# One weighted-sum group per graph, behind the next graph's first transpose, and keys projected in two separate halves

**Profiler page.** How to read it: one execution, slowest core, us unless ns; L and a number is a source line. 1 busy time by engine, 2 the same in 40 slices (tenths; PEclk the granted TensorE clock), 3 DMA queues, 4 the chain that set the end, 5 groups by cost and what they waited for, 6 DMA issues and landing times.

```text
span 1376.2 us, 39819 instructions
## 1 busy us (share of the span) xinstructions
PE 1291.6 (94%) x11768; PEld 1088.3 (79%) x11768; DVE 1039.1 (76%) x3841; ACT 1054.4 (77%) x3187; POOL 588.0 (43%) x912
## 2 busy tenths in 40 slices
PE   5999969999999999999679999699999999999994
PEld 4888858888888888888479888588888888888883
DVE  5788847787787877877569998477877878778774
ACT  3444448888888888888458777488888888888884
POOL 3555513444454454444323333134444544544444
PEclk9999989999999999999989999799999999999998
DMA  4333210010001001000022222100100010010000
GB/s 142 103 112 113 100 62 25 32 48 31 30 34 42 30 30 46 30 30 31 31 76 98 102 107 91 39 25 32 48 31 30 36 40 30 30 46 30 30 31 24
DMA packets 50731, 71.66 MB, mean 52 GB/s; under 512 B 6000, under 2 KB 26096, under 8 KB 50672
## 3 DMA queue, kind: packets, MB, share of 16 engines
q1 hardware_dynamic: 50672, 70.93, 14.4%
HBM read 12.20 MB, written 8.39 MB: 15 GB/s over the span
## 4 chain that ended last, share of the span: by engine, by line
PE 82%; DVE 8%; issue 5%; DMA 1%; ACT 1%; POOL 1%; DVEq 1%; SPq 0%; POOLq 0%; ACTq 0%
PE ps L236 37%; PE ps L727 19%; PE ps L714 10%; PE ps L742 9%; PE ps L400 3%; PE ps L757 2%; DVE probs L1124 1%; DVE stats L431 1%; DVE probs_t L1133 1%; PE ps L1050 1%; DVE probs_t L1179 1%; DMA x_res<-y_out 1%; PE ps L286 0%; DMA x_res<-in_L_gnn_Wo 0%; DVE mean_var L439 0%
## 5 line engine op out<-in xcount | busy, mean ns | idle before, releaser
L843 ACT ACTIVATE probs<-probs,neg_max 128x256 f32<-128x256 f32 x1024 | 509.5, 502 | 44.2 <-DVE neg_max L917 44.1
L917 DVE CUSTOM_DVE_ANT_0 probs<-ps,mask 128x256 f32<-128x256 f32 x1024 | 367.8, 416 | 23.7 <-PE ps L714 23.7
L727 PE MATMUL ps<-ident,probs 128*128 128x128 f32 x2048 | 322.5, 280 | 11.9 <-DVE probs_t L925 6.6
L727 PEld LDWEIGHTS ps<-ident,probs 128*128 128x128 f32 x2048 | 225.7, 141 | 108.7 <-issue 64.6
L647 POOL TENSOR_SCALAR recip_rep<-recip,defined 128x256 f32<-128x256 f32 x128 | 59.6, 476 | 380.4 <-DVE recip L930 380.4
L851 ACT ACTIVATE probs_t<-ps 128x512 f32<-128x512 f32 x256 | 153.1, 598 | 84.1 <-PE ps L727 84.1
L843 ACT ACTIVATION_READ_ACCUMULATOR probs<-probs,neg_max 128x1 f32 x1024 | 197.4, 193 | 0.0
L925 DVE COPY probs_t<-ps 128x512 f32<-128x512 f32 x256 | 175.5, 686 | 10.4 <-PE ps L727 8.0
L413 DVE TENSOR_TENSOR xt_l<-ps,xt_h 128x512 fp32r<-128x512 f32 x96 | 66.0, 688 | 143.8 <-ACT xt_h L408 143.7
L714 PE MATMUL ps<-k_sb,q_sb 32*128 32x256 f32 x2048 | 148.5, 404 | 17.1 <-issue 17.1
L458 POOL TENSOR_SCALAR y_out<-y_sb,mean_var,rstd 128x256 f32<-128x256 f32 x128 | 155.3, 1218 | 16.8 <-POOL rstd L450 16.8
(11 more groups left out here) (181 smaller groups left out, 3391.4 us busy)
## 6 DMA issues: line engine op xcount, KB each, us to landing
x_res<-y_out SPq DMA_DIRECT2D x96, 256.0 KB, 2.3
x_in<-x_res SPq DMA_DIRECT2D x96, 256.0 KB, 2.3
x_in<-in_x SPq DMA_DIRECT2D x32, 256.0 KB, 2.7
out_y<-y_out SPq DMA_DIRECT2D x32, 256.0 KB, 2.1
x_res<-in_L_gnn_W SPq DMA_DIRECT2D x3, 256.0 KB, 4.8
x_res<-in_L_gnn_Wq SPq DMA_DIRECT2D x2, 256.0 KB, 4.9
x_res<-in_L_gnn_Wk SPq DMA_DIRECT2D x2, 256.0 KB, 5.2
x_res<-in_L_gnn_Wv SPq DMA_DIRECT2D x2, 256.0 KB, 5.2
```

The costliest lines, as they stand in the source:

```text
L727: last = nc.tensor.transpose(ps[:, BANK_PT, kt * N + qt * P:kt * N + (qt + 1) * P], probs[:, h, qt, kt * P:(kt + 1) * P], ident[:])
L843: last = nc.scalar.activation(probs[:, h, qt, :], probs[:, h, qt, :], ACT.Exp, bias=neg_max[:, g.par, j:j + 1], scale=-1.0, accum_out=sums ...
L917: last = nc.vector.tensor_tensor_reduce(probs[:, h, qt, :], ps[:, BANK_S + h % HG, qt * N:(qt + 1) * N], mask[:, qt, :], -SCALE, HIGHEST, ...
```

**Old kernel.**

| What | Value |
|---|---|
| median of 3 runs | 1377.64 us (1375.98 to 1377.82) |
| the profiled execution | 1378.27 us, span 1376.2 us |
| PE busy | 1291.6 us, 94% of the span |
| DVE (VectorE) busy | 1039.1 us, 76% |
| ACT (ScalarE) busy | 1054.4 us, 77% |
| PE in the chain that ended last | 82% |
| mean granted TensorE clock | 0.976 of full speed |
| first matmul of q, two steps in turn (timeline of PE, layer 1) | 522.66 and 537.51 us |
| copy of an even head (L925, DVE), mean | 686 ns |

**Task.**

```python
q, k, v = split_heads(h @ Wq.T + bq), split_heads(h @ Wk.T + bk), split_heads(h @ Wv.T + bv)
scores = jnp.einsum('bhqd,bhkd->bhqk', q, k) * scale          # 8 heads of 32
scores = jnp.where(adj == 0, -jnp.inf, scores)
attn = jax.nn.softmax(scores, axis=-1)
out = jnp.einsum('bhqk,bhkd->bhqd', attn, v)
return out.transpose(0, 2, 1, 3).reshape(b, n, 256) @ Wo.T + bo
x = _layernorm(x + layer(x))
```

**Patch.** The two `pv` groups of a graph become one of 32 matmuls, which stands between T0 and T1 of the next graph. The second half of the k projection moves to where the first `pv` group was, between T4 and T5. Since all eight heads now wait for the next graph's T0, heads 0 to 3 get a second set of buffers (by the graph's parity). VectorE copies head 4 ahead of k, and ScalarE's copy of the transposed input waits for k, which is now the last reader of the one before.

```diff
--- before.py
+++ after.py
@@ -137,7 +137,7 @@
         k_sb = sb("k_sb", [P, 2, DT, N])
         v_sb = sb("v_sb", [P, 2, NT, D])
         probs = sb("probs", [P, H, NT, N])
-        probs_t = sb("probs_t", [P, H, NT * N])
+        probs_t = sb("probs_t", [P, H + HG, NT * N])
         maxes = sb("maxes", [P, 2, NT])
         neg_max = sb("neg_max", [P, 2, 2 * H])
         sums = sb("sums", [P, 2, 2 * H])
@@ -729,20 +729,20 @@
                                 probs[:, h, qt, kt * P:(kt + 1) * P], ident[:])
                     last.then_inc(S["pt_ps"], 1)
 
-                def pv(g, ot):
-
-                    if ot == 0:
-                        pe.wait_ge(S["v_ready"], g.count(1, 1))
-                        wait(pe, S["o_ready"], g.count())
-                    pe.wait_ge(S["pt_even"], g.count(H // 2, 2 * ot + 2))
-                    pe.wait_ge(S["pt_odd"], g.count(H // 2, 2 * ot + 2))
-                    for kt in range(NT):
-                        for a in range(HG):
-                            h = ot * HG + a
-                            last = nc.tensor.matmul(ps[a * DH:(a + 1) * DH, BANK_O, ot * N:(ot + 1) * N],
-                                                    v_sb[:, g.par, kt, h * DH:(h + 1) * DH],
-                                                    probs_t[:, h, kt * N:(kt + 1) * N],
-                                                    start=(kt == 0), stop=(kt == NT - 1))
+                def pv(g):
+
+                    pe.wait_ge(S["v_ready"], g.count(1, 1))
+                    wait(pe, S["o_ready"], g.count())
+                    pe.wait_ge(S["pt_even"], g.count(H // 2, H // 2))
+                    pe.wait_ge(S["pt_odd"], g.count(H // 2, H // 2))
+                    for ot in range(DT):
+                        for kt in range(NT):
+                            for a in range(HG):
+                                h = ot * HG + a
+                                last = nc.tensor.matmul(ps[a * DH:(a + 1) * DH, BANK_O, ot * N:(ot + 1) * N],
+                                                        v_sb[:, g.par, kt, h * DH:(h + 1) * DH],
+                                                        probs_t[:, buffer(g, h), kt * N:(kt + 1) * N],
+                                                        start=(kt == 0), stop=(kt == NT - 1))
                     last.then_inc(S["pv_done"], 1)
 
                 def transpose_recip(g):
@@ -782,7 +782,7 @@
                     if now:
                         transpose_probs(g, 0)
                     if before:
-                        pv(g + -1, 1)
+                        pv(g + -1)
                     if now:
                         transpose_probs(g, 1)
                     if before:
@@ -792,14 +792,15 @@
                         transpose_probs(g, 2)
                     if after:
                         k(g + 1, 0)
-                        k(g + 1, 1)
                     if now:
                         transpose_probs(g, 3)
                     if after:
                         v(g + 1)
                     if now:
                         transpose_probs(g, 4)
-                        pv(g, 0)
+                    if after:
+                        k(g + 1, 1)
+                    if now:
                         transpose_probs(g, 5)
                     if g.has(2):
                         if after:
@@ -829,7 +830,7 @@
 
                 def v_copy(g):
                     act.wait_ge(S["v_ps"], g.count(1, 1))
-                    wait(act, S["pv_done"], g.count(2, -2))
+                    wait(act, S["pv_done"], g.count(1, -1))
                     nc.scalar.activation(v_sb[:, g.par, :, :],
                                          ps[:, BANK_X, :].rearrange("p (t d) -> p t d", t=NT), ACT.Copy
                                          ).then_inc(S["v_ready"], 1)
@@ -847,8 +848,8 @@
 
                 def pt_odd(g, h):
                     act.wait_ge(S["pt_ps"], g.count(H, h + 1))
-                    wait(act, S["pv_done"], g.count(2, h // HG - 1))
-                    nc.scalar.activation(probs_t[:, h, :], ps[:, BANK_PT, :], ACT.Copy
+                    wait(act, S["pv_done"], g.count(1, -1 if h < HG else 0))
+                    nc.scalar.activation(probs_t[:, buffer(g, h), :], ps[:, BANK_PT, :], ACT.Copy
                                          ).then_inc(S["pt_odd"], 1)
 
                 def recip_t_copy(g):
@@ -891,7 +892,7 @@
                         exps(g, 6)
                         pt_odd(g, 5)
                     if g.has(2):
-                        self.act_xt_high(act, g + 2, S["v_ps"])
+                        self.act_xt_high(act, g + 2, S["k_ps"])
                     if now:
                         exps(g, 7)
                 return step
@@ -921,8 +922,8 @@
 
                 def pt_even(g, h):
                     dve.wait_ge(S["pt_ps"], g.count(H, h + 1))
-                    wait(dve, S["pv_done"], g.count(2, h // HG - 1))
-                    nc.vector.tensor_copy(probs_t[:, h, :], ps[:, BANK_PT, :]).then_inc(S["pt_even"], 1)
+                    wait(dve, S["pv_done"], g.count(1, -1 if h < HG else 0))
+                    nc.vector.tensor_copy(probs_t[:, buffer(g, h), :], ps[:, BANK_PT, :]).then_inc(S["pt_even"], 1)
 
                 def recip_sums(g):
                     dve.wait_ge(S["exp_ready"], g.count(H, H))
@@ -930,7 +931,7 @@
                     nc.vector.reciprocal(recip[:], sums[:, g.par, :]).then_inc(S["recip_ready"], 1)
 
                 def normalize_o(g):
-                    dve.wait_ge(S["pv_done"], g.count(2, 2))
+                    dve.wait_ge(S["pv_done"], g.count(1, 1))
                     dve.wait_ge(S["recip_t_ready"], g.count(1, 1))
                     wait(dve, S["o_low"], g.count())
                     nc.vector.tensor_tensor(o_t[:].rearrange("p t n -> p (t n)"), ps[:, BANK_O, :],
@@ -966,10 +967,10 @@
                         masked_max(g, 5)
                         masked_max(g, 6)
                         masked_max(g, 7)
+                    if now:
+                        pt_even(g, 4)
                     if after:
                         k_copy(g + 1)
-                    if now:
-                        pt_even(g, 4)
                     if g.has(2):
                         self.dve_xt_low(dve, g + 2)
                     if after and not g.is_number(-1):
@@ -980,6 +981,11 @@
                     if after and not g.is_number(-1):
                         masked_max(g + 1, 1)
                 return step
+
+
+        def buffer(g, h):
+
+            return g.par * HG + h if h < HG else HG + h
 
 
         class GraphAttention(Layer):
```

**Estimate beforehand.** TensorE's order of work was taken to set the pace unless the bank-freeing chain came late. +0.9 - 0.06, about +0.83 us a graph over 64 steps, a little less at layer ends, gave +52 us: 1429 us, range 1405 to 1443.

**Effect.** Change in run time: +3.4%.

The changed kernel takes 1424.11 us (1423.76 to 1426.19, 4 runs) beside 1377.73 us for the kernel before on the same chip: a ratio of 1.0342, 95% interval 1.0324 to 1.036, 46 us slower.

The account below looks back on a forecast made before the run.

Parts of the forecast that it names:

- the main mechanism: Attention layers: each stretch between two transposes lasts the larger of TensorE's work in it and the chain that frees the bank.
- half of k taken out ahead of the transpose of head 3: Between the transposes of heads 2 and 3: TensorE has 0.76 us less to do, which becomes a wait, not a saving.
- T4 to T5: Between the transposes of heads 4 and 5: the copy of head 4 makes about 1.47 us from 1.53, saving only 0.06.
- TensorE's own work in the stretch: Between the transposes of heads 4 and 5: first pv group out, half of k in, leaving TensorE about 1.15 us.
- T2 to T3: Between the transposes of heads 2 and 3: chain untouched, so T3 still comes 4.04 us behind T1.
- The extra work between T0 and T1: Between the transposes of heads 0 and 1: second group of 16, 1.00 us less about 0.1 for tile shape, 0.9 in full.
- The 14.85 us of a graph: Attention layers before the change: time of one graph, 537.51 - 522.66, with next to no TensorE idle time.
- The head of the chain: From T1 to T3: ScalarE's copies to the normalization at 527.59, then mask and maximum of head 4, then copy of head 2.
- The way to the other side: Two shape changes of 0.15 us saved, head 2's copy earlier: 0.2 us a graph net gain, 1365 us; chance of faster 0.06.

**Why the prediction was right.**

T0 to T7 are the transposes of the probabilities of heads 0 to 7; TensorE (PE in the profile) writes them all to one PSUM bank, which VectorE (even heads) or ScalarE (odd heads) copies out before the next.

**What was predicted and what came.** About 0.83 us a graph over 64 graph steps of attention, 1429 us, range 1405 to 1443, slower at nine in ten. Measured: 1424.1 us, 0.75 us a graph in the trace. The direction and the main mechanism held: the merged group costs its full length where it went, and where it came from a copy, not TensorE's work, sets the time. Several terms were off, and one bound was left out.

**The main cause** is that merging takes the first weighted-sum group (1.00 us) out of the stretch between the transposes of heads 4 and 5, and puts it between those of heads 0 and 1. Where it was, it filled time in which the one PSUM bank of the transposes wasn't free anyway; where it went, TensorE had no wait to fill. With the sums merged and k left in one place (the second set of buffers and the earlier copy of head 4 kept) the kernel took 1425.4 us, the whole 46 us. The new stretch costs 0.87 us (2.40 instead of 1.53), the old one gives back 0.15 (1.38 instead of 1.53). That the old one waits for the copy of head 4 is shown too: with half of that copy left out, the same kernel took 1407.5 us.

**Splitting k doesn't help.** The prediction said that half of k taken out ahead of the transpose of head 3 would leave a wait, since the mask of head 4 and the copy of head 2 take as long as all of k did. The trace shows it: PE is free at 546.00 and the transpose starts at 546.73. With half of that copy left out, the changed kernel fell by 17 us, from 1424.1 to 1407.4 us; leaving out half of it and half of head 4's in the kernel before was worth 2.0 us. So this wait is made by the change.

**The terms that were mis-sized.** T4 to T5 was put at 1.47 us and measured 1.38: the copy of head 4 starts 0.63 us behind the transpose (549.30 - 548.67), not 0.7, so 0.15 us came back and not 0.06. In the kernel before, it started 0.74 us behind T4 (532.34 - 531.60), with the copy of k ahead of it; what its new place ahead of k is worth was not measured alone. TensorE's own work in the stretch was put at 1.15 us, where the terms written there make 1.25 (1.53 - 1.00 + 0.72); it measured 1.15 (549.82 - 548.67), and since the copy takes longer, nothing hung on it. T2 to T3 was put at no change from 1.94 us and measured 1.94 and 1.80 in turn, 0.07 less in the mean, about what the stretch behind T3 grew by (T3 to T4, 1.93 instead of 1.87). The sum had neither; they cancel. The extra work between T0 and T1 was put at 0.9 us, with 0.1 us for the change of tile shape that no row was named for; it measured 0.87. The 14.85 us of a graph was read from one of two steps that alternate; the mean is 14.92.

**The head of the chain** to the copy of head 2 was named as the normalization of the weighted sums. The profile's chain names the scores of heads 4 to 7 in its place. VectorE's timeline speaks for the prediction: the normalization ends at 545.25 (544.56 + 0.69) and the mask of head 4 starts at 545.29, and in the next graph it starts at 560.86, as the normalization that started at 560.25 ends. No run told the two apart. Both hang on the transpose of head 1, which is why the chain kept its length: T3 comes 4.04 and 3.90 us behind T1 in turn, against 4.04 before, where the chain alone would have allowed about 3.92 (529.57 + 0.05 - 525.70).

**What the sum left out**: the copy of k as a third bound. With k in halves the scores of the next graph wait for it. In the changed kernel it shows as 0.04 us a graph only (T5 to T6, 2.14 instead of 2.10), since T5 itself waits for the copy of head 4, right behind which the copy of k runs. That the prediction lost so little by leaving it out is luck. It is seen alone when k is split in the kernel before (1440.9 us, the scores waiting 0.25 to 0.28 us a graph), and when half of the copies of heads 2 and 4 is left out in the changed kernel: 1406.9 us, hardly better than the 1407.4 us with half of head 2's alone.

**The way to the other side**, a net gain by fewer changes of tile shape and an earlier copy of head 2, at 1365 us, had a true part. One group of 32 takes 1.87 us to the next transpose (542.69 - 540.82), two of 16 take 1.00 each: merging does save 0.13 us of TensorE's work. The Trainium skill, in TensorEngine Tiling (Array Packing), Key Properties, says that changing the tiling mode drains TensorE; the merged group has one such pair of changes less, and the 0.13 us agree with that, though no run shows that the drain is their cause. The copy of head 2, though, came hardly earlier: it started 3.30 and 3.15 us behind T1 in turn, against 3.18 before.

**The bill of a graph.** TensorE's own work in the three stretches T0 to T1, T2 to T3 and T4 to T5 went from 5.00 us (1.53 + 1.94 + 1.53) to 4.76 (2.40, then 546.00 - 544.79 = 1.21, and 1.15): 0.24 us less. The waits are 0.73 or 0.59 us (530.95 - 530.24 - 0.12) ahead of T3 and 0.23 ahead of T5, 0.89 in the mean, and the stretches T3 to T4 and T5 to T6 are 0.06 and 0.04 us longer. This makes 0.75 us, as measured.

**What to carry to other kernels.**

When independent work fills the gaps between the steps of a chain that shares one buffer, work taken off an engine that looks fully busy need not save time. Work it out gap by gap, by the longer of the engine's work and of the buffer's way round. Merging two fillers moves one out of a gap that stays as long without it into one that grows by all of it. Before filling the hole with other work, see what that work did where it was, and who waits for its result.

**What the runs showed of the hardware.**

A VectorE copy of 128x512 fp32 out of PSUM took 689 ns in the mean in the changed kernel, and one of 128x256 took 0.42 to 0.43 us where half a copy was left out: half the columns save 0.27 us, not half. The Trainium skill, in VectorE: DVE Perf Modes, the section on the TRN2 errata, gives (N+151)/0.96 ns for an fp32 `tensor_tensor`; taken as an estimate for a copy it makes 691 and 424 ns, and the trace agrees. The table of the same section has 120 + FD cycles at 0.96 GHz (FD the columns) for VectorE from PSUM to SBUF. An estimate by it is 658 and 392 ns; both are some 30 ns below the measured times, which decide.

A busy share can't be taken for work: PE's busy time grew by 12.1 us (1291.6 to 1303.7) with the same matmuls, and its share of the span fell only from 94% to 92%, while it waited some 0.89 us of every 15.67 us graph. The ends of matmuls in the profile are modelled, and so only 0.58 of the 0.73 us ahead of T3, and none of the 0.23 us ahead of T5, is shown as idle; the distance from the last matmul's start shows both.
